# Third layer, cross attention: two heads a step, scores on half the contraction rows each

## The diff under test

`Part` gets `abreast`, 2 for the third layer's cross attention and 1 for every other part. With 2, the scores of items n and n+1 are issued at even n after the waits for both; the turnings of a pair, and ScalarE's copies of them, come together at the step of the pair's odd item; values stay at the odd step. Queries and keys are cut to the 64 partitions of the head.

```diff
+    def abreast_of(self, k):
+        n = self.abreast
+        return range(k - n + 1, k + 1) if k % n == n - 1 else ()
...
         def scores(ph, k):
-            m = ph.first + k
-            for sem, count in S.free(i, m, *ph.ready(k)):
-                pe.wait_ge(sem, count)
+            own = ph.abreast_of(k + ph.abreast - 1)
             width = ph.keys * ph.tiles
-            for g in range(ph.n):
-                last = pe.matmul(S.bank(m)[:ph.rows, g * width:(g + 1) * width], ph.q(k, g), ph.k(k, g), start=True, stop=True)
-            last.then_inc(S.full.sem, 1)
+            for n in own:
+                for sem, count in S.free(i, ph.first + n, *ph.ready(n)):
+                    pe.wait_ge(sem, count)
+            for n in own:
+                for g in range(ph.n):
+                    last = pe.matmul(S.bank(ph.first + n)[:ph.rows, g * width:(g + 1) * width], ph.q(n, g), ph.k(n, g), start=True, stop=True)
+                last.then_inc(S.full.sem, 1)
 
         def turns(ph, k):
-            m = ph.first + k
-            for sem, count in TR.free(i, m, self.scaled[ph.scaled_by].this(ph.scaled0 + k)):
-                pe.wait_ge(sem, count)
-            for g in range(ph.n * ph.tiles):
-                last = pe.transpose(...)
-            last.then_inc(TR.full.sem, 1)
+            for n in ph.abreast_of(k):
+                m = ph.first + n
+                for sem, count in TR.free(i, m, self.scaled[ph.scaled_by].this(ph.scaled0 + n)):
+                    pe.wait_ge(sem, count)
+                for g in range(ph.n * ph.tiles):
+                    last = pe.transpose(...)
+                last.then_inc(TR.full.sem, 1)
...
         def turned(ph, k):
             if ph.turned_by == "act":
-                self.turned_copy(act, i, ph, k, copy)
+                for n in ph.abreast_of(k):
+                    self.turned_copy(act, i, ph, n, copy)
...
+        def half_of(k, a):
+            n = 64 * (cross_at(k)[1] % 2)
+            return a[n:n + 64, :]
...
-        cross = Part("c", PAIR * H, DH, T, lambda k, g: q(*cross_at(k)), lambda k, g: ckT[:, cross_at(k)[1] // 2, :],
+        cross = Part("c", PAIR * H, DH, T, lambda k, g: half_of(k, q(*cross_at(k))), lambda k, g: half_of(k, ckT[:, cross_at(k)[1] // 2, :]),
...
-                     ..., bias=lambda k: biasC[:, cross_at(k)[1], :])
+                     ..., bias=lambda k: biasC[:, cross_at(k)[1], :], abreast=2)
```

More of the change, by code:

```diff
@@ L203, in __init__ @@
     def __init__(self, name, items, dh, rows, q, k, val, ready, val_ready, place, out, bias=None, grouped=False, sides=2, tiles=CT,
-                 turned_by="act", emptied_by="dve", scaled_by="dve", ring=None):
+                 turned_by="act", emptied_by="dve", scaled_by="dve", ring=None, abreast=1):
+        self.abreast = abreast
         self.name, self.items, self.dh, self.rows, self.q, self.k, self.val, self.ready = name, items, dh, rows, q, k, val, ready
@@ L305, in scores @@
         def scores(ph, k):
-            m = ph.first + k
-            for sem, count in S.free(i, m, *ph.ready(k)):
-                pe.wait_ge(sem, count)
+            own = ph.abreast_of(k + ph.abreast - 1)
             width = ph.keys * ph.tiles
-            for g in range(ph.n):
-                last = pe.matmul(S.bank(m)[:ph.rows, g * width:(g + 1) * width], ph.q(k, g), ph.k(k, g), start=True, stop=True)
-            last.then_inc(S.full.sem, 1)
-        def turns(ph, k):
-            m = ph.first + k
-            for sem, count in TR.free(i, m, self.scaled[ph.scaled_by].this(ph.scaled0 + k)):
-                pe.wait_ge(sem, count)
-            for g in range(ph.n * ph.tiles):
-                last = pe.transpose(TR.bank(m)[:ph.keys, g * ph.rows:(g + 1) * ph.rows], p[:ph.rows, m % self.p_slots, g * ph.keys:(g + 1) * ph.keys],
-                                    ident[:ph.rows, :ph.rows])
-            last.then_inc(TR.full.sem, 1)
+            for n in own:
[5 more added lines that the diff above has]
+                last.then_inc(S.full.sem, 1)
+        def turns(ph, k):
+            for n in ph.abreast_of(k):
[3 more added lines that the diff above has]
+                for g in range(ph.n * ph.tiles):
+                    last = pe.transpose(TR.bank(m)[:ph.keys, g * ph.rows:(g + 1) * ph.rows], p[:ph.rows, m % self.p_slots, g * ph.keys:(g + 1) * ph.keys],
+                                        ident[:ph.rows, :ph.rows])
+                last.then_inc(TR.full.sem, 1)
         def values(ph, k):
@@ L461, in turned @@
             if ph.turned_by == "dve":
-                self.turned_copy(dve, i, ph, k, copy)
+                for n in ph.abreast_of(k):
+                    self.turned_copy(dve, i, ph, n, copy)
         def outputs(ph, k):
@@ L2077, in layer2 @@
                    bias=lambda k: biasS[:, own_at(k)[1] * G:(own_at(k)[1] + 1) * G, :], grouped=True)
-        cross = Part("c", PAIR * H, DH, T, lambda k, g: q(*cross_at(k)), lambda k, g: ckT[:, cross_at(k)[1] // 2, :],
+        cross = Part("c", PAIR * H, DH, T, lambda k, g: half_of(k, q(*cross_at(k))), lambda k, g: half_of(k, ckT[:, cross_at(k)[1] // 2, :]),
                      lambda k, g, t: cv[:, t, cross_at(k)[1], :], cross_ready, cross_values_ready,
-                     lambda k: (f"cO{cross_at(k)[0]}{cross_at(k)[1] // 8}", cross_at(k)[1] % 8 // 2 * T), cross_out, bias=lambda k: biasC[:, cross_at(k)[1], :])
+                     lambda k: (f"cO{cross_at(k)[0]}{cross_at(k)[1] // 8}", cross_at(k)[1] % 8 // 2 * T), cross_out, bias=lambda k: biasC[:, cross_at(k)[1], :], abreast=2)
         beside_own = {8: [("y0", "dve"), ("ck06", "dve")], 9: [("ck07", "dve")], 10: [("cv000", "act")]}
```

## The program it belongs to

```python
sim = jnp.einsum('bhnd,bhmd->bhnm', q, k)            # n = 112, m = 375, d = 64
sim = (sim + rel_pos_bias(rel_emb, n, m)) * SCALE
attn = jax.nn.softmax(sim, axis=-1)
out = jnp.einsum('bhnm,bhmd->bhnd', attn, v)
out = out.transpose(0, 2, 1, 3).reshape(b, n, NUM_HEADS * HEAD_DIM)
return out @ wo + bo
```

## Where the time went without the edit

| what | value |
|---|---|
| median of 3 runs | 3669.17 us (3668.32 to 3670.8) |
| the profiled execution: time / span | 3673.39 / 3671.6 us |
| TensorE busy, whole span | 3435.7 us (94%) |
| VectorE / ScalarE busy, whole span | 1881.6 / 1912.8 us (51% / 52%) |
| third layer, 2013 to 3100 us: TensorE busy of 1087 us | 1075.53 us, granted clock 1.00 |
| the same stretch: VectorE / ScalarE busy | 539.45 / 569.83 us |
| L311, cross scores of the third layer | x512 records, median 478 ns each; their weight loads 177 ns each |

### One profiled run, no edit

One profiled execution on the slowest core, in us unless ns is written; L12 is line 12 of the kernel. 1 busy time (PEld: TensorE's weight loads), 2 busy tenths in 40 slices (PEclk: granted clock), 3 DMA queues, 4 the chain that ended last, 5 costly groups with the idle time before them and its releaser, 6 DMA issues. The chain is left out here.

```text
span 3671.6 us, 67713 instructions
## 1 busy us (share of the span) xinstructions
PE 3435.7 (94%) x21748; PEld 2524.7 (69%) x21748; DVE 1881.6 (51%) x5735; ACT 1912.8 (52%) x5549; POOL 397.5 (11%) x488
## 2 busy tenths in 40 slices
PE   8999999999997999999988999999999998798887
PEld 6778778778775666666656666667666675565665
DVE  3654654644644444455544554455445444656655
ACT  3553543544544555656644554555555454366666
POOL 2101101101102111001101000000000000211111
PEclk9999999999998999999999999999999999899999
DMA  6000000000004000000001000000000000000000
GB/s 207 4 12 15 4 12 15 4 12 15 4 3 150 14 8 5 13 13 13 13 6 55 9 8 11 8 12 9 8 15 9 8 10 14 12 18 22 13 27 5
DMA packets 58462, 75.11 MB, mean 20 GB/s; under 512 B 6752, under 2 KB 55584, under 8 KB 57024
## 3 DMA queue, kind: packets, MB, share of 16 engines
q1 hardware_dynamic: 58176, 71.45, 6.3%
HBM read 64.04 MB, written 7.40 MB: 19 GB/s over the span
## 5 line engine op out<-in xcount | busy, mean ns | idle before, releaser
L161 PE MATMUL l_bank<-l_xT,weights_of_layers_and 128*128 128x224 f32 x2816 | 616.7, 371 | 14.8 <-ACT l_xT L1143 8.0
L161 PEld LDWEIGHTS l_bank<-l_xT,weights_of_layers_and 128*128 128x128 f32 x2816 | 542.4, 199 | 58.4 <-ACT l_xT L1143 8.7
L389 ACT ACTIVATE l_pT<-l_bank 125x336 f32<-125x336 f32 (+2 forms) x736 | 347.6, 472 | 321.1 <-PE l_bank L319 310.8
L319 PEld LDWEIGHTS l_bank<-identity,l_p 112*125 112x125 f32 (+2 forms) x2336 | 332.1, 177 | 198.6 <-issue 112.0
L319 PE MATMUL l_bank<-identity,l_p 112*125 112x112 f32 (+2 forms) x2336 | 387.7, 278 | 36.2 <-ACT l_p L363 30.8
L406 ACT ACTIVATE l_p<-l_p,l_nm 112x375 f32<-112x375 f32 x384 | 233.2, 607 | 234.3 <-DVE l_nm L444 233.0
L161 PE MATMUL l_bank<-weights_of_layers_and,l_cT 128*125 128x256 f32 (+2 forms) x960 | 303.8, 454 | 13.6 <-DVE l_queries_or_hidden L1845 9.3
L161 PE MATMUL l_bank<-l_cT,weights_of_layers_and 128*128 128x375 f32 x832 | 304.0, 494 | 0.0
L710 POOL TENSOR_TENSOR l_ve<-l_mv,eps 112x2 f32<-112x2 f32 (+1 forms) x89 | 17.3, 195 | 2438.8 <-DVE l_mv L704 2438.8
L402 ACT ACTIVATE l_p<-l_p,l_nm 112x112 f32<-112x112 f32 x512 | 192.2, 377 | 149.4 <-DVE l_nm L440 130.8
L341 PEld LDWEIGHTS l_bank<-l_pT,l_cv 125*64 125x64 f32 (+1 forms) x3648 | 162.8, 130 | 137.0 <-issue 97.0
(11 more groups left out here) (255 smaller groups left out, 5887.4 us busy)
## 6 DMA issues: line engine op xcount, KB each, us to landing
l_cT<-in_ctx_turned SPq DMA_DIRECT2D x32, 375.0 KB, 3.5
l_cx<-in_ctx SPq DMA_DIRECT2D x16, 375.0 KB
context_rows<-in_ctx_reversed SPq DMA_DIRECT2D x16, 375.0 KB
tokens<-x_after_layer SPq DMA_DIRECT2D x25, 224.0 KB, 2.5
x_after_layer<-l_z SPq DMA_DIRECT2D x24, 224.0 KB, 2.4
weights_of_layers_and<-bias_lines_kept SPq DMA_DIRECT2D x1, 2625.0 KB, 15.6
weights_of_layers_and<-in_L_xattn_w_fused SPq DMA_DIRECT2D x1, 2048.0 KB, 10.9
weights_of_layers_and<-in_L_xattn_w_ff SPq DMA_DIRECT2D x1, 2048.0 KB, 12.8
```

The lines of the kernel that those rows point to most:

```text
L161: last = pe.matmul(out, left, right, start=(k == 0), stop=(k == len(pairs) - 1))
L319: last = pe.transpose(TR.bank(m)[:ph.keys, g * ph.rows:(g + 1) * ph.rows], p[:ph.rows, m % self.p_slots, g * ph.keys:(g + 1) * ph.keys], i ...
L389: return act.activation(out, src, ACT.Copy)
```

## On the chip

The kernel needs nearly the same time, 0.37% less.

| | before | after |
|---|---|---|
| median | 3670.94 us (3668.32 to 3672.28, 6 runs) | 3657.01 us (3655.04 to 3660.4, 6 runs) |
| ratio after / before | | 0.9963, 95% interval 0.9952 to 0.9975 |
| profiled execution: time / span | 3673.39 / 3671.6 us | 3660.4 / 3658.6 us |
| TensorE busy / the rest of the span | 3435.7 / 235.9 us | 3404.9 / 253.7 us |

A forecast was written before the change was run, and what follows sets the result against it. TensorE was taken to bound the third layer. Saving 0.32 us a pair over 16 pairs x 8 turns gives 41 us; with four pairs of 16 gaining half, 36 us, from 3669 to 3633 us, range 3622 to 3658.

The forecast's parts named there:

- TensorE bounds the third layer: Third layer, 2013 to 3100 us: TensorE busy 1075.5 of 1087 us, so work removed comes off the time unless new waits appear.
- Three passes instead of four: Cross scores of a pair: first, second beside first, second; one pass of 0.32 us saved a pair, 41 us in all.
- No cost for row halves: Cross scores on rows 0-63 and 64-127: the 36 us forecast held no charge for using halves.
- its sentence on the other side: Cross scores: halves don't overlap and a 0.18 us weight load a pair is unhidden; 23 us more, 3692 us; slower 0.06.
- Grouping the turnings saves nearly nothing: Cross attention's turnings, issued together for a pair: almost no time saved.
- Waits of 5 us: Cross pairs with hardly any side work, four of 16: only half the gain, 36 us saved where 41 were counted.
- both score banks free together: Start of a cross pair: scores may wait for both banks; the second is free 2.46 us after the pair starts.
- pairs without side work: Cross attention: such a pair holds at most 2.92 us of TensorE work, 2.6 less the saving, so part may return as wait.

## Afterwards

### Why the prediction was wrong

The prediction gave 3633 us: a saving of 0.32 us in each of 128 pairs of scores (41 us), less 5 us of waits. Measured were 3657 us against 3671. It had the direction, the bottleneck and the fact of an overlap right. It missed the waits, and in the work it took off it was nearly right by luck, out of two errors that cancel.

The main cause: of the 23 us by which the profiled kernel's saving fell short (13 where 36 were forecast), 15 are new time in which TensorE waits. Between the first and the last cross score of the third layer its work fell by 37.5 us, not far from the 41 forecast, but its idle time rose by 20.0 us where 5 were forecast, and the end of the layer took 3.9 us more. Three steps between before and after, each one kernel apart. Busy and idle are TensorE's from the first to the last cross score; the last column is the time from there to the fourth layer's first score:

| step | median us | busy | idle | end of layer |
|---|---|---|---|---|
| before | 3671 | 1067.4 | 8.1 | 83.9 |
| two heads a step, all rows | 3679 (+8) | 1068.1 (+0.7) | 14.9 (+6.8) | 83.3 (-0.6) |
| the same on 64 rows, both heads on one half | 3720 (+41) | 1108.6 (+40.5) | 14.0 (-0.9) | 84.4 (+1.1) |
| the change: the heads on different halves | 3657 (-63) | 1029.9 (-78.8) | 28.1 (+14.1) | 87.8 (+3.4) |

- **TensorE bounds the third layer, and work taken out of its stream comes off the time.** It was 1075.5 of 1087 us busy at clock 1.00. True only in part: of the 78.8 us of work that the overlap took out, 63 came off the time, and 14.1 turned into waits.
- **Three passes instead of four, 0.32 us saved a pair.** This step failed. A pass is one of the two records of an fp32 product. The prediction had each head's two passes in order, with only the middle two side by side. The trace shows both first passes starting together and both second passes starting together, 0.41 us later: two steps. With both heads on one half the scores took 1.45 us a pair, on different halves 0.82, so the overlap alone saves 0.63 us there; over all 128 pairs TensorE's work fell by 0.62 us a pair (78.8 us).
- **No cost for row halves.** This is the term that was missing: 0.32 us a pair (40.5 us over 128), measured between two kernels with the same pairing, order and number of passes, where one contracts over 128 rows and the other over 64. Up to four places pay about 0.1 us each: the last turning ahead of the scores, the first pass, the last pass, and the first pass of a projection behind. Where the values follow, on column halves, only the first two are new. With one head a step and no overlap to pay for it, row halves made the kernel 65 us slower. The prediction had such a cost (a weight load no longer hidden, 0.18 us a pair), but only in its sentence on the other side and with the overlap gone; in fact both happen together. 78.8 us less 40.5 and the 0.7 of the pairing leaves 37.5 us, 0.29 a pair, beside a forecast of 0.32: that these are close is luck. A pair with a context projection saves less (3.89 us where it took 4.08), one without side work more (2.48 us where it took 2.82, from values to values).
- **Grouping the turnings saves nearly nothing.** Right: paired on all rows, TensorE was busy 0.7 us more.
- **Waits of 5 us.** This is the step that cost the most: the idle time between first and last cross score grew by 20.0 us. The mechanism named, both score banks free together, is there at 9.1 us, but not where it was looked for. I counted pairs without side work in the middle of the pipeline; the wait stands once a turn at its start, where the first two pairs follow each other with no values and turnings between (1.1 us x 8). The others weren't foreseen: the values wait for ScalarE's copies of two turned tiles, which now come late together (7.0 us, 0.6 before), and when the pipeline drains the next projection waits for its tokens (6.8 us, 1.2 before). About 7 us of waits come with the pairing alone; the rest appears when the scores get shorter. With the first and part of the second filled by side work that was there anyway the kernel took 3649 us, 8 us less; the same moves on the kernel before gave 2.
- **The end of the layer, not in the prediction.** Behind the last cross score it took 3.9 us longer. There the granted clock fell to 0.50 while the kernel before still had 1.00, and the layer's last projection took 6.07 us instead of 3.68. The change with its waits filled shows the same (5.94 us). In the kernels in which no two heads overlap, on row halves too, this projection took 3.68 us, though paired on all rows TensorE waits for turned tiles there as well (1.04 and 0.62 us). What made the clock fall sooner is not shown.

The Trainium skill, in "TensorE: Matmul & The Clock Gate", Part 3 on packing small matmuls, says that products on different row groups run concurrently, with some 4 ns between their starts. The trace agrees within its rounding: both records of the first step start at 2592.11. The same part of that page of the Trainium skill, in "The mechanism" under what overlaps and what doesn't, says that weight loads overlap running matmuls only when the row group differs. Here a measurement differs. With all rows the scores' load begins 0.10 us ahead of their matmul, beside turnings on the same rows that run until 2600.78; in the change, with halves behind whole rows, load and matmul begin together. The weight loads and matmuls of the paired kernel on all rows:

```profile
2600.52 0.91 PEld L318 LDWEIGHTS l_bank<-l_ckT,l_qz 128*112 128x112 f32 x4
```

```profile
2599.97 0.81 PE L327 MATMUL l_bank<-identity,l_p 112*125 112x112 f32 x6
2600.62 1.43 PE L318 MATMUL l_bank<-l_ckT,l_qz 128*112 128x375 f32 x4
```

and the loads of the change, whose matmuls also start at 2592.11:

```profile
2592.11 0.27 PEld L318 LDWEIGHTS l_bank<-l_ckT,l_qz 64*112 64x112 f32 x4
```

So what isn't hidden seems to be the load at a change of shape, which would fit the 0.1 us at each border; it is a reading of starts, no run separates it, and why the array would hold the load back is not shown.

### What to carry to other kernels

Two small products on disjoint row halves really run as one, but count what the array pays for going to halves and back (0.32 us a burst here, against 0.62 saved) and don't leave any product on a half without a partner: that cost 0.25 us each and gained nothing. Such an entry cost could have been read before the change, where the stream already goes between whole rows and column halves: a score took 0.72 us ahead of the values and 0.63 elsewhere. When two items of a pipeline are issued together, look for its new waits at the start and the end of each phase, where little else stands between them, and put side work there. And read such a saving between two marks inside the stage: the busy time of the whole kernel gave 31 us here where the stage's own work fell by 37.5, since other stages ran at a lower granted clock.

### What the runs showed of the hardware

- Two fp32 products issued one behind the other on row halves run as both first passes and then both second passes, 0.82 us together; they don't run staggered by one pass.
- A pass over 64 rows takes no less time than one over 128 (0.32 us for 375 columns, both heads on one half); only the overlap pays.
- Going from whole rows to halves and back costs about 0.1 us on either side of each border, with the granted clock at 1.00 (40.5 us of TensorE's time over 128 bursts).
- With the same instructions left, the layer's last projection took 6.07 us where the granted clock was 0.50 (1.2 GHz) and 3.68 us where it was 1.00 (2.4 GHz).
